# Cross-attention with a feed-forward block: the head rebuilt, and identity transposes in TensorE's gaps

**Profile.** The page is one execution under the profiler, slowest core; times in us unless marked ns, Lnnn a source line. Parts: engine busy times, 40 slices in busy tenths (PEclk is TensorE's granted clock), DMA queues, the critical chain, the costliest instruction groups (busy, mean ns, idle before and its releaser), DMA issues.

```text
span 232.4 us, 6725 instructions
## 1 busy us (share of the span) xinstructions
PE 198.7 (85%) x2448; PEld 159.8 (69%) x2448; DVE 138.1 (59%) x284; ACT 122.0 (52%) x281; POOL 97.5 (42%) x180
## 2 busy tenths in 40 slices
...
GB/s 179 196 379 207 185 144 87 55 3 6 6 6 7 179 96 4 8 1 6 79 159 66 6 6 6 7 1 6 24 4 0 23 27 3 0 3 45 0 0 49
...
## 3 DMA queue, kind: packets, MB, share of 16 engines
...
## 4 chain that ended last, share of the span: by engine, by line
PE 66%; DVE 7%; POOL 6%; DMA 5%; SPq 5%; issue 4%; ACT 4%; POOLq 0%; DVEq 0%; ACTq 0%
PE ps_bg L742 25%; PE ps_bg L892 11%; PE ps_st L768 10%; PE ps_bg L844 10%; PE ps_bg L736 6%; PE ps_s L757 4%; SPq L364 4%; DMA qstack<-mT 2%; DMA qstack<-hi_q 2%; ACT probs L552 2%; POOL x2n L311 2%; DMA pos_sb<-in_fside_BxSx 1%; DVE by_sin L650 1%; DVE by_cos L649 1%; POOL rstd L392 1%
## 5 line engine op out<-in xcount | busy, mean ns | idle before, releaser
L666 DVE TENSOR_REDUCE mneg<-ps_s 128x2 f32<-128x512 f32 x128 | 82.1, 684 | 31.5 <-PE ps_s L757 30.5
L552 ACT ACTIVATE probs<-ps_st 128x512 f32<-128x512 f32 x128 | 71.2, 593 | 24.2 <-PE ps_st L768 24.0
L768 PE MATMUL ps_st<-qstack,kstack 32*128 32x128 f32 x512 | 46.2, 286 | 5.5 <-DMA qstack<-mT 3.2
L768 PEld LDWEIGHTS ps_st<-qstack,kstack 32*128 32x128 f32 x512 | 35.7, 186 | 18.9 <-issue 11.6
L757 PE MATMUL ps_s<-kstack,qstack 30*128 30x256 f32 x256 | 35.3, 335 | 6.1 <-DMA qstack<-hi_q 4.1
L844 PE MATMUL ps_bg<-probs,vaug 128*32 128x128 f32 x1024 | 34.4, 275 | 0.1
L742 PE MATMUL ps_bg<-x2nT,up 128*128 128x128 f32 x256 | 31.8, 279 | 1.2 <-ACT moe L578 1.0
L742 PEld LDWEIGHTS ps_bg<-x2nT,up 128*128 128x128 f32 x256 | 29.8, 192 | 2.8 <-ACT moe L578 1.2
L892 PE MATMUL ps_bg<-down,inner 128*128 128x256 f32 x128 | 28.9, 380 | 0.0
L844 PEld LDWEIGHTS ps_bg<-probs,vaug 128*32 128x32 f32 x1024 | 26.4, 109 | 3.2 <-issue 0.7
L308 POOL TENSOR_TENSOR inner<-whole 128x512 f32<-128x512 f32 x14 | 14.6, 1042 | 31.2 <-ACT whole L585 22.7
...
## 6 DMA issues: line engine op xcount, KB each, us to landing
...
qstack<-mT SPq DMA_DIRECT2D x64, 4.0 KB
...
```

Source lines behind the costliest of these rows:

```text
L552: act.activation(probs[M % NPROBS][:, i, :, :, :], ps_st[k % NST][:].rearrange("p (s t n) -> p s t n", s=2, t=T), ACT.Exp, scale=SCALE).th ...
L666: dve.tensor_reduce(mneg[M % NNEG][:, i, :], ps_s[k % NS][:].rearrange("p (s k) -> p s k", s=2), AX.X, ALU.max, negate=True).then_inc(s_fr ...
L768: return pe.matmul(ps_st[ST_NO[M, i] % NST][:, at:at + P], kstack[b % 2][strip(i), 2 * m + s, tile(k)], qstack[b % 2][strip(i), 2 * m + s, ...
```

**Timings so far.**

| | us |
|---|---|
| time, median of 2 runs | 237.92 (236.41 to 239.42) |
| the profiled execution's own time | 234.18 |
| span of the profile | 232.4 |
| TensorE busy | 198.7 (85%) |
| VectorE busy | 138.1 (59%) |
| ScalarE busy | 122.0 (52%) |
| GpSimd busy | 97.5 (42%) |

**Computes.**

```python
h = layernorm(x)
q, (k, v) = h @ Wq, split(ctx @ Wkv)          # 32 heads of 8
q, k = rope(q, pos), rope(k, pos)             # angles from pos, cos and sin
x = x + softmax(q @ k.T / sqrt(8)) @ v @ Wout + bout
h = layernorm(x)
scale = sum(top_k(h @ gate_w, 2))
y = relu(h @ up_w) ** 2 @ down_w + (h @ expert_w) * scale
out = x + layernorm(y) * gamma + beta
```

**Change tried.**

- The constant rows of the stacks (zeros in q, ones in k) come from a small tile `fill` by DMA on ScalarE's queue, four transfers for each pair of stacks; before, GpSimd set the whole stacks. TensorE now waits for them, and no longer SyncE's scatters.
- The permutation of the weight columns goes from ScalarE to GpSimd, as does the second part of the spreading of the table; the norms of both layers go from GpSimd to VectorE.
- The first scatter of q goes out on ScalarE's queue; the others stay on SyncE's. Each of the six transfers of a scatter is now a step of its own. The buffers of the rotation, and their semaphores, are apart for q and k.
- The large weight loads (`wout`, `up`, `down`, `expert`) are issued behind the first scatters.
- `warm.n` steps, n transposes of the identity into a score bank, stand in TensorE's order: 71 in all, before the first burst.
- The orders of all five engines are new over the whole kernel, and in a burst the halves of the plain scores come in the other order (`S_PHASE`).

```diff
 PE_ORDER = """
-cT.0 V.0 TR.0 K.0 xT.0.0 cT.1 xT.0.1 Q.0.0 TR.1 TR.2 Q.0.1 xT.1.0 TR.3 K.1 V.1 cT.2 B.0.1 Q.1.0 B.0.2 xT.2.0
-B.0.3 K.2 MT.0 B.0.4 B.0.5 B.0.6 MT.1 B.1.7 Q.2.0 xT.3.0 B.2.8 MT.2 B.3.9 PV.0 B.4.10 MT.3 B.5.11 PV.1 MT.4
...
-B.56.62
-up1.3 B.57.63 W.5 MT.30 B.58.64 up0.2 B.59.0 MT.31 x2T.4 B.60.0 up0.3 B.61.0 E.3 x2T.5 up1.4 dna.2 dna.3 dnb.2
-dnb.3 E.4 up1.5 E.5 up0.4 PV.26 PV.27 PV.28 B.62.0 PV.29 B.63.0 PV.30 B.64.0 up0.5 PV.31 o.6 o.7 aT.6 aT.7 W.6
-W.7 dna.4 dna.5 dnb.4 dnb.5 x2T.6 x2T.7 E.6 up1.6 E.7 up0.6 up1.7 up0.7 dna.6 dna.7 dnb.6 dnb.7
+warm.8 cT.0 warm.26 xT.0.0 warm.3 TR.0 Q.0.0 K.0 xT.0.1 warm.18 Q.0.1 warm.16 TR.1 TR.2 TR.3 V.0 B.0.1 xT.1.0
+cT.1 B.0.2 Q.1.0 K.1 B.0.3 MT.0 B.0.4 xT.2.0 V.1 B.0.5 cT.2 Q.2.0 B.1.6 MT.1 K.2 B.2.7 MT.2 PV.0 B.3.8 xT.3.0
...
+PV.27 up0.5 B.58.63 MT.30 o.6 B.59.64 up1.5 B.60.0 aT.6 MT.31 B.61.0 W.6 PV.28 B.62.0 PV.29 x2T.6 B.63.0 PV.30
+up0.6 B.64.0 up1.6 PV.31 dna.4 o.7 dnb.4 aT.7 E.5 E.6 W.7 dna.5 dnb.5 x2T.7 E.7 up0.7 up1.7 dna.6 dna.7 dnb.6
+dnb.7
 """
 DVE_ORDER = """
-ang bn1.0.0 bn1.0.1 nm1.0.0 bn1.1.0 dK.k.0 nm1.0.1 pad.k.0 dQ.q.0.0 lo.k.0 pad.q.0.0 lo.q.0.0 dQ.q.0.1 pad.q.0.1
...
+ang.0 bn1.0.0 ang.1 ang.2 nm1.0.0 bn1.0.1 nm1.0.1 dQ.q.0.0 dK.k.0 pad.k.0 pad.q.0.0 lo.k.0 lo.q.0.0 dQ.q.0.1
...
 """
 ACT_ORDER = """
-probe acT.0 wpermk sin aV.0 spr.0 wpermq aTR.0 spr.1 axT.0.0 acT.1 exptab hi.k.0 axT.0.1 aTR.1 hi.q.0.0 aTR.2
...
+ldpos probe cst.0 acT.0 sin spr.0 axT.0.0 aTR.0 axT.0.1 hi.k.0 hi.q.0.0 shi.q.0.0.0 shi.q.0.0.1 shi.q.0.0.2
+shi.q.0.0.3 slo.q.0.0.0 slo.q.0.0.1 hi.q.0.1 aTR.1 aTR.2 aTR.3 exptab aV.0 axT.1.0 acT.1 cst.1 aMT.0 axT.2.0
...
 """
 POOL_ORDER = """
-ident stackq.0 stackk.0 vconst.0 vconst.1 rs1.0.0 rs1.0.1 stackq.1 rs1.1.0 stackk.1 nm1.1.0 rs1.2.0 nm1.2.0
...
+ident fill wpermk rs1.0.0 wpermq rs1.0.1 spr.1 vconst.0 vconst.1 rs1.1.0 rs1.2.0 mh.0 pad.k.1 pad.q.1.0 mh.1
...
 """
 SP_ORDER = """
-ldc.0 ldwkv ldx.0.0 ldx.0.1 ldwq ldc.1 ldx.1.0 ldwout ldexpert ldup lddown ldc.2 ldx.2.0 ldc.3 ldx.3.0 ldvec
-shi.k.0 slo.k.0 slo.q.0.0 shi.q.0.0 shi.q.0.1 slo.q.0.1 shi.k.1 slo.k.1 shi.q.1.0 sM.0 slo.q.1.0 sM.1 sM.2 sM.3
...
+ldwkv ldc.0 ldx.0.0 ldx.0.1 ldwq ldx.1.0 ldc.1 ldc.2 ldx.2.0 ldx.3.0 ldc.3 shi.k.0.0 shi.k.0.1 shi.k.0.2
+slo.k.0.0 shi.k.0.3 slo.k.0.1 shi.q.0.1.0 slo.q.0.1.0 slo.q.0.1.1 shi.q.0.1.1 shi.q.0.1.2 shi.q.0.1.3 ldwout
+ldvec ldup lddown ldexpert sM.0 shi.k.1.0 shi.k.1.1 shi.k.1.2 shi.k.1.3 shi.q.1.0.0 slo.k.1.0 slo.k.1.1 sM.1
...
 """
-S_PHASE = 1
+S_PHASE = 0
...
+        def to_strips(eng, e):
+
+            what, w, b, n = e[0], e[1], e[2], cols(e)
+            to = (kstack if w == "k" else qstack)[b % 2]
...
+            c, half = copies[e[-1] // 2], e[-1] % 2
+            eng.dma_start(to[2 * c + half::8, :, n].bitcast(f32), source[:, half, n].bitcast(f32)).then_inc(done, 16)
...
-                elif what == "stackq":
-                    pool.memset(qstack[e[1]][:].bitcast(f32), 0.0).then_inc(stack_const, 1)
-                elif what == "stackk":
-                    pool.memset(kstack[e[1]][:].bitcast(f32), 1.0).then_inc(stack_const, 1)
+                elif what == "fill":
+                    pool.memset(fill[:, 0, :], 0.0).then_inc(fill_ready, 1)
+                    pool.memset(fill[:, 1, :], 1.0).then_inc(fill_ready, 1)
...
+                elif what == "cst":
+
+                    act.wait_ge(fill_ready, 2)
+                    for to, value in ((qstack, 0), (kstack, 1)):
+                        for r in range(6, 8):
+                            act.dma_start(to[e[1]][r::8, :, :].bitcast(f32),
+                                          fill[:, value, :].unsqueeze(1).broadcast_to((HG * 4, G, N)))\
+                                .then_inc(stack_const[e[1]], 16)
...
+                elif what == "warm":
+
+                    for _ in range(e[1]):
+                        pe.transpose(ps_st[NST - 1][:, 0:P], ident[:], ident[:])
```

More of the change, by code:

```diff
@@ L17 @@
[L17 to L21, removed]
@@ new lines @@
+B.4.9 MT.3 Q.3.0 B.5.10 PV.1 B.6.11 MT.4 B.7.12 PV.2 B.8.13 MT.5 PV.3 B.9.14 o.0 B.10.15 MT.6 aT.0 B.11.16 W.0
+PV.4 B.12.17 MT.7 B.13.18 PV.5 x2T.0 B.14.19 MT.8 E.0 B.15.20 up0.0 B.16.21 MT.9 up1.0 B.17.22 PV.6 PV.7 B.18.23
+MT.10 V.2 B.19.24 cT.3 o.1 K.3 B.20.25 MT.11 aT.1 PV.8 B.21.26 W.1 PV.9 B.22.27 MT.12 dna.0 B.23.28 dnb.0
+B.24.29 MT.13 x2T.1 PV.10 B.25.30 PV.11 E.1 B.26.31 MT.14 o.2 up1.1 B.27.32 aT.2 PV.12 W.2 B.28.33 MT.15 up0.1
+B.29.34 PV.13 x2T.2 B.30.35 MT.16 E.2 B.31.36 up0.2 B.32.37 MT.17 up1.2 B.33.38 PV.14 PV.15 B.34.39 MT.18 o.3
@@ L31 @@
[L31 to L35, removed]
@@ new lines @@
+pad.q.0.1 bn1.1.0 lo.q.0.1 nm1.1.0 bn1.2.0 rd.0.0 rd.0.1 nm1.2.0 rd.0.2 rd.0.3 dQ.q.1.0 rd.1.0 dK.k.1 rd.1.1
+rd.1.2 rd.1.3 bn1.3.0 rd.2.0 rd.2.1 dQ.q.2.0 rd.2.2 rd.2.3 dK.k.2 rd.3.0 rd.3.1 nm1.3.0 rd.3.2 rd.3.3 rd.4.0
+rd.4.1 dQ.q.3.0 rd.4.2 rd.4.3 rd.5.0 rd.5.1 rd.5.2 rd.5.3 rd.6.0 rd.6.1 rd.6.2 rd.6.3 do.0 rd.7.0 rd.7.1 rd.7.2
+rd.7.3 dW.0 bn2.0 rd.8.0 rd.8.1 nm2.0 rd.8.2 rd.8.3 rd.9.0 rd.9.1 dE.0 rd.9.2 rd.9.3 rd.10.0 rd.10.1 rd.10.2
+rd.10.3 rd.11.0 rd.11.1 rd.11.2 rd.11.3 do.1 dK.k.3 rd.12.0 rd.12.1 rd.12.2 rd.12.3 dW.1 bn2.1 rd.13.0 rd.13.1
@@ new lines @@
+rd.13.2 rd.13.3 nm2.1 dy.0 bn3.0 rd.14.0 rd.14.1 yg.0 fin.0 rd.14.2 rd.14.3 dE.1 rd.15.0 rd.15.1 do.2 rd.15.2
+rd.15.3 dW.2 bn2.2 rd.16.0 rd.16.1 nm2.2 rd.16.2 rd.16.3 rd.17.0 rd.17.1 dE.2 rd.17.2 rd.17.3 rd.18.0 rd.18.1
+rd.18.2 rd.18.3 rd.19.0 rd.19.1 do.3 rd.19.2 rd.19.3 rd.20.0 rd.20.1 rd.20.2 rd.20.3 dW.3 bn2.3 rd.21.0 nm2.3
+rd.21.1 rd.21.2 rd.21.3 dy.1 bn3.1 rd.22.0 rd.22.1 yg.1 dE.3 fin.1 rd.22.2 rd.22.3 rd.23.0 rd.23.1 rd.23.2
+rd.23.3 do.4 rd.24.0 rd.24.1 rd.24.2 rd.24.3 dW.4 bn2.4 rd.25.0 rd.25.1 nm2.4 dy.2 bn3.2 rd.25.2 rd.25.3 yg.2
@@ L41 @@
+fin.2 rd.26.0 rd.26.1 dy.3 bn3.3 rd.26.2 rd.26.3 dE.4 yg.3 fin.3 rd.27.0 rd.27.1 rd.27.2 rd.27.3 rd.28.0 rd.28.1
+rd.28.2 rd.28.3 do.5 rd.29.0 rd.29.1 rd.29.2 rd.29.3 dW.5 bn2.5 rd.30.0 rd.30.1 nm2.5 rd.30.2 rd.30.3 rd.31.0
+rd.31.1 do.6 rd.31.2 rd.31.3 dW.6 bn2.6 nm2.6 do.7 dy.4 bn3.4 yg.4 dE.5 fin.4 dE.6 dW.7 bn2.7 nm2.7 dy.5 bn3.5
+yg.5 dE.7 fin.5 sq0.7 sq1.7 dy.6 bn3.6 yg.6 dy.7 fin.6 bn3.7 yg.7 fin.7
 """
 ACT_ORDER = """
-probe acT.0 wpermk sin aV.0 spr.0 wpermq aTR.0 spr.1 axT.0.0 acT.1 exptab hi.k.0 axT.0.1 aTR.1 hi.q.0.0 aTR.2
@@ new lines @@
+ex.4.0 ex.4.1 ex.4.2 ex.4.3 aMT.6 aaT.0 ex.5.0 ex.5.1 aPV.4 ex.5.2 aMT.7 ex.5.3 ex.6.0 ex.6.1 aPV.5 ax2.0 ex.6.2
+ex.6.3 aMT.8 aE.0 ex.7.0 ex.7.1 aup0.0 ex.7.2 aMT.9 ex.7.3 aup1.0 ex.8.0 ex.8.1 aPV.6 aPV.7 ex.8.2 aMT.10 ex.8.3
+aV.2 acT.3 ex.9.0 ex.9.1 ex.9.2 aMT.11 ex.9.3 aaT.1 hi.k.3 aPV.8 ex.10.0 hi.q.3.0 ex.10.1 aPV.9 ex.10.2 aMT.12
+ex.10.3 ex.11.0 ex.11.1 ex.11.2 aMT.13 ax2.1 ex.11.3 aPV.10 ex.12.0 ex.12.1 aPV.11 aE.1 aMT.14 ex.12.2 ex.12.3
+aup1.1 ex.13.0 aaT.2 ex.13.1 aPV.12 ex.13.2 aMT.15 ex.13.3 aup0.1 ex.14.0 ex.14.1 ax2.2 aPV.13 ex.14.2 aMT.16
@@ new lines @@
+ex.14.3 aE.2 ex.15.0 ex.15.1 aup0.2 ex.15.2 aMT.17 ex.15.3 aup1.2 ex.16.0 ex.16.1 aPV.14 aPV.15 ex.16.2 aMT.18
+ex.16.3 ex.17.0 ex.17.1 aV.3 aaT.3 ex.17.2 ex.17.3 aMT.19 aPV.16 ex.18.0 ex.18.1 aPV.17 ex.18.2 aMT.20 ex.18.3
+ex.19.0 ax2.3 ex.19.1 ex.19.2 aMT.21 ex.19.3 aE.3 aup0.3 ex.20.0 ex.20.1 aup1.3 ex.20.2 aMT.22 ex.20.3 aPV.18
+aPV.19 ex.21.0 ex.21.1 aPV.20 ex.21.2 aMT.23 aaT.4 ex.21.3 ex.22.0 ex.22.1 ex.22.2 aMT.24 ex.22.3 ex.23.0
+ex.23.1 ex.23.2 ax2.4 ex.23.3 ex.24.0 aMT.25 ex.24.1 aE.4 aup0.4 ex.24.2 aMT.26 ex.24.3 aup1.4 aPV.21 ex.25.0
@@ L61 @@
+ex.25.1 aMT.27 aPV.22 ex.25.2 ex.25.3 aPV.23 ex.26.0 ex.26.1 aPV.24 ex.26.2 aMT.28 aaT.5 ex.26.3 ex.27.0 ex.27.1
+aPV.25 ex.27.2 aMT.29 ex.27.3 aPV.26 ex.28.0 ax2.5 ex.28.1 aPV.27 aup0.5 ex.28.2 aMT.30 ex.28.3 ex.29.0 ex.29.1
+aup1.5 ex.29.2 aaT.6 aMT.31 ex.29.3 ex.30.0 ex.30.1 aPV.28 ex.30.2 ex.30.3 aPV.29 ax2.6 ex.31.0 ex.31.1 aPV.30
+aup0.6 ex.31.2 ex.31.3 aup1.6 aPV.31 aaT.7 aE.5 aE.6 ax2.7 aE.7 aup0.7 aup1.7
 """
 POOL_ORDER = """
-ident stackq.0 stackk.0 vconst.0 vconst.1 rs1.0.0 rs1.0.1 stackq.1 rs1.1.0 stackk.1 nm1.1.0 rs1.2.0 nm1.2.0
@@ L70 @@
+sq0.5 mh.31 sq1.5 rs2.6 x2b.6 sq1.6 rs3.4 sq0.6 rs2.7 x2b.7 rs3.5 rs3.6 rs3.7
 """
 SP_ORDER = """
-ldc.0 ldwkv ldx.0.0 ldx.0.1 ldwq ldc.1 ldx.1.0 ldwout ldexpert ldup lddown ldc.2 ldx.2.0 ldc.3 ldx.3.0 ldvec
-shi.k.0 slo.k.0 slo.q.0.0 shi.q.0.0 shi.q.0.1 slo.q.0.1 shi.k.1 slo.k.1 shi.q.1.0 sM.0 slo.q.1.0 sM.1 sM.2 sM.3
-sM.4 sM.5 sM.6 sM.7 sM.8 sM.9 shi.k.2 shi.q.2.0 sM.10 slo.k.2 slo.q.2.0 sM.11 sM.12 sM.13 sM.14 sM.15 sM.16
-sM.17 shi.k.3 shi.q.3.0 sM.18 slo.k.3 slo.q.3.0 out.0 sM.19 sM.20 sM.21 sM.22 sM.23 sM.24 sM.25 sM.26 sM.27
@@ L76 @@
-sM.28 sM.29 out.1 sM.30 sM.31 out.2 out.3 out.4 out.5 out.6 out.7
+ldwkv ldc.0 ldx.0.0 ldx.0.1 ldwq ldx.1.0 ldc.1 ldc.2 ldx.2.0 ldx.3.0 ldc.3 shi.k.0.0 shi.k.0.1 shi.k.0.2
+slo.k.0.0 shi.k.0.3 slo.k.0.1 shi.q.0.1.0 slo.q.0.1.0 slo.q.0.1.1 shi.q.0.1.1 shi.q.0.1.2 shi.q.0.1.3 ldwout
+ldvec ldup lddown ldexpert sM.0 shi.k.1.0 shi.k.1.1 shi.k.1.2 shi.k.1.3 shi.q.1.0.0 slo.k.1.0 slo.k.1.1 sM.1
```

(153 more changed lines are left out.)

96 lines of the change are left out of this document (36 added, 60 removed).

**Estimate beforehand.** The prediction took the kernel behind the head as bound by TensorE, with losses in head and tail. Its terms, 4.3 + 3.7 + 1.5, about 9.5 us saved, gave 228.4 us, range 220.5 to 234.5.

**After the run.** Change in run time: +3.0%.

The kernel became slower: 243.07 us median (237.88 to 244.89, 11 runs) against 234.13 (231.85 to 239.42, 10 runs), ratio 1.030, 95% interval 1.021 to 1.040. Some executions of either kernel are a few per cent longer with nothing changed; every ratio here leaves these out on both sides, the medians do not. The profiled execution took 241.40 us.

The account below looks back on a forecast made before the run.

Parts of the forecast that it names:

- The first burst 4 to 4.5 us earlier, all on the path: Head: k and q scatters issued side by side start the first score burst at 24.2 us, not 28.08; 4.3 in the sum.
- the 16.6: Head: time in us when k's scatter issues began before, from which six for k and six for q end at 20.5.
- The fillers keep the clock up and give back 3.7 us: Head: 71 identity transposes, 9.4 us mostly in idle time, were to keep the clock up; 3.7 us in the sum.
- two stretches of low clock: Clock 0.50 at 29 to 33 us and 0.57 at 44 to 48; to give back 2.0 and 1.7 us.
- The tail gives 1.5 us: Tail from 210 us, 5.8 us of TensorE idle: up- and down-projections spread earlier win back about 1.5 us.
- The 1 MB of constants costs little: Constants now sent by DMA, together with the norms on VectorE, were to cost little on the path; no term.
- The 9.5 us: Whole kernel: total saving forecast, 4.3 for the first burst, 3.7 for the clock and 1.5 for the tail.
- The other side: Head: fillers before real work and permutation on GpSimd delay the first burst to about 32 us; 242 us; slower 0.05.

**Why the prediction was wrong.**

**The main cause.** The change put the loads of the large weights behind the first scatters, on the queue that next has to send the maxima of the first head group, and that transfer is what TensorE waits for. The maxima were issued 5.7 us after they were ready, behind the issues of the loads, then travelled 7.2 us, and TensorE stood 7.7 us. In this wait the clock fell to its lower level, where it stayed, at 0.50 to 0.59, through the 16 us from 44 to 60. With the loads of the up and down weights taken out of the changed kernel, the wait is gone and the ratio falls from 1.030 to 1.003 (0.997 to 1.009). That is not all gain from the place of the loads, as the kernel before loses something by them too: with both kernels free of these loads the changed one is still 2.6 us behind (233.12 and 230.56 us, one profiled execution each), where it is 7.2 us behind with them. With all the late loads and the vectors alone put into the kernel before, it became 4.6% slower, there in part because GpSimd waited 9.9 us for a late vector.

**The loads were moved, and their passage was not priced.** The prediction named the move of the large loads behind the scatters and gave it no term, which puts it at nothing. In the kernel before, the DMA engines were full from 12 to 18 us (share 1.06); in the changed one they are at 0.28 there, and full from 36 to 44. Moving the loads back alone does not mend it: with the loads early in the changed kernel the first plain scores start at 29.7 us instead of 22.6, and it is still 2.4% slower than before (1.6 to 3.3%). So the order decides which transfer waits for the weights: the scatters or the first maxima.

**"The first burst 4 to 4.5 us earlier, all on the path".** The prediction took an earlier start of the first score burst as time saved in full. The start came 5.5 us earlier, better than forecast, because the scatters left at 14.9 us and not at the 16.6 that the sum took over from before. "All on the path" was the step that failed. Before its first burst, the kernel before had done 13.4 us of TensorE's work in 28.1 us; the changed one did 6.9 us (17.5 less 10.6 of fillers) in 22.6. Without real work are 14.7 us in one and 15.7 in the other: 6.5 us less work stood ahead of the burst, and TensorE had gained nothing by then. By the first transposed scores it had lost: 19.6 us of real work done in 44.4 us, against 23.75 in 41.9.

**The fillers keep the clock up and give back 3.7 us.** The prediction counted on identity transposes in TensorE's gaps to lift two stretches of low clock. They did fit into idle time: 10.6 us in all, forecast 9.4. But they end at 17 us. Without them the clock is at 1.00 from 12 to 18 us too, and the time ratio is 1.031 instead of 1.030; from 24 to 28 us it is even higher without them, 0.96 and not 0.51. The loss to a low clock grew from 5.8 us to 9.9: this is the sum, over stretches of mostly 2 us up to 66 us, of TensorE's busy time times the missing share of the clock. Some 6.6 us of it lie between 44 and 60 us, behind the wait for the maxima.

**The tail gives 1.5 us.** The prediction expected the new order of up- and down-projections to save 1.5 us of TensorE's idle time at the end. In the last 22.4 us, TensorE is idle for 5.8 us before and for 6.0 after: nothing was gained. A gain of the new order came elsewhere: 1.5 us less idle between 60 us and the tail.

**"The 1 MB of constants costs little".** Sending the constant rows by DMA was put at nearly nothing. Here it depends on what stands behind them. With the weights late, setting the rows by memset changed nothing that can be told from noise (1.028). With the weights early it moved both kinds of scores forward by 2 us; the ratio, 1.017 instead of 1.024, is within the noise of both.

**The base of the number.** The 9.5 us were taken off 237.92 us, the median of two executions. Over ten, the kernel before has 234.13, so 3.8 us of the distance between forecast and kernel before were in the base.

**The other side.** The strongest way named to a slower kernel gave 242 us, near the measured 243.07, by luck: it had the fillers and the permutation of the weight columns hold the first burst back to 32 us, and that burst started at 22.58.

Still open: with the loads early again and the constant rows set by memset, the kernel stays 1.7% slower (0.6 to 2.8%), though the plain scores start half a microsecond earlier than before the change and the transposed ones 0.2 later. By the start of the transposed scores TensorE has done 19.6 us of real work in that kernel and 23.75 in the kernel before. The work put behind the first bursts is thus the likely reason, and it was not isolated.
